# Key-value products of the recurrent layers written back into TensorE's bank

### What is the reference?

```
def step(s, rkvw):                       # s: [b, 32 heads, 8, 8]
    r_t, k_t, v_t, w_t = rkvw            # each [b, 32 heads, 8]
    a = k_t[..., :, None] * v_t[..., None, :]
    out = jnp.einsum('bhi,bhij->bhj', r_t, u * a + s)
    s = a + w_t[..., :, None] * s
    return (s, out)
_, out = jax.lax.scan(step, s0, rkvw)    # over the 56 steps
```

### What does the change do?

The ring `kv` in SBUF goes. The product writes its result into the bank from which it read the broadcast, and the scan takes it from there. A semaphore of its own (`kv`) tells the scan that the product is done. The bank is given back by the scan: where `room` waited for the product of a broadcast, it waits for its scan (`state`). The product's wait for the scan three units back goes with the ring. No instruction is added, removed or moved on any engine; line numbers behind the first edit fall by one.

```
@@ tiles and semaphores of rwkv
-        kv = sb("kv", [P, 3, N])
...
-        used = {n: sem(n + "_used") for n in PRODUCTS}
+        used = {n: sem(n + "_used") for n in PRODUCTS if n != "vb"}
...
-                 "sx2a sx2b kk x2 dec_w g_th summed").split()
+                 "sx2a sx2b kk x2 dec_w g_th summed kv").split()
@@ TensorE, room(unit)
                     if before[unit]:
                         name, i, c = before[unit]
-                        pe.wait_ge(used[name], PRODUCTS[name] * c + i + 1)
+                        read = s["state"] if name == "vb" else used[name]
+                        pe.wait_ge(read, PRODUCTS[name] * c + i + 1)
@@ VectorE, scan(c)
                             dve.wait_ge(made["vb"], 16 * c + i + 1)
-                            if i >= 3:
-                                dve.wait_ge(s["state"], 16 * c + i - 2)
-                            dve.tensor_tensor(by_batch(kv[:, i % 3]), kt[:, k, :, 0:L],
-                                              by_batch(ps[:, bank["vb", i, c], 0:N]), ALU.mult).then_inc(used["vb"], 1)
+                            kv = ps[:, bank["vb", i, c], 0:N]
+                            dve.tensor_tensor(by_batch(kv), kt[:, k, :, 0:L], by_batch(kv), ALU.mult)\
+                               .then_inc(s["kv"], 1)
                         if i >= 1:
                             m = i - 1
                             k = m // HS
-                            dve.wait_ge(used["vb"], 16 * c + m + 1)
+                            dve.wait_ge(s["kv"], 16 * c + m + 1)
                             if m >= 3:
                                 dve.wait_ge(s["rs"], 16 * c + m - 2)
-                            dve.tensor_tensor_scan(state[:, m % 3], w[:, k], kv[:, m % 3], 0.0, ALU.mult, ALU.add)\
+                            dve.tensor_tensor_scan(state[:, m % 3], w[:, k], ps[:, bank["vb", m, c], 0:N], 0.0, ALU.mult, ALU.add)\
                                .then_inc(s["state"], 1)
```

### What did one profiled run look like?

How to read it: one execution, slowest core, us unless ns; L and a number is a source line. 1 busy time by engine, 2 the same in 40 slices (tenths; PEclk the granted TensorE clock), 3 DMA queues, 4 the chain that set the end, 5 groups by cost and what they waited for, 6 DMA issues and landing times. The chain is left out here.

```text
span 3262.3 us, 63509 instructions
## 1 busy us (share of the span) xinstructions
PE 2860.0 (88%) x18753; PEld 1510.2 (46%) x18753; DVE 2025.3 (62%) x4196; ACT 1415.0 (43%) x3023; POOL 657.0 (20%) x482
## 2 busy tenths in 40 slices
PE   6899999999999999999868888799999997888885
PEld 3344444444444444444334444466666654544443
DVE  4667776776767677677457787344444441168775
ACT  2255555555555555555612221254444443222221
POOL 4221122122112212212023333000000001033331
PEclk8799999999999999999978999799999998899997
DMA  7332433343343333334010000111110100100000
GB/s 211 107 108 75 121 108 94 103 120 102 83 122 108 86 111 111 92 101 102 16 63 1 1 1 1 54 28 34 27 34 27 34 15 29 60 1 6 6 1 12
DMA packets 117234, 205.16 MB, mean 63 GB/s; under 512 B 39765, under 2 KB 84546, under 8 KB 116546
## 3 DMA queue, kind: packets, MB, share of 16 engines
q1 hardware_dynamic: 115010, 198.32, 21.1%
q10 hardware_dynamic: 1920, 2.75, 0.4%
HBM read 156.09 MB, written 44.59 MB: 62 GB/s over the span
## 5 line engine op out<-in xcount | busy, mean ns | idle before, releaser
L596 DVE CUSTOM_DVE_ANT_0 masked<-ps_a,mask 112x750 f32<-112x750 f32 x1024 | 941.8, 936 | 383.4 <-PE ps_a L483 360.0
L556 ACT ACTIVATE probs<-ps_a 128x448 f32<-128x448 f32 (+1 forms) x1536 | 743.2, 542 | 552.7 <-PE ps_a L449 545.4
L483 PE MATMUL ps_a<-ks,q_row 96*112 96x375 bf16 x2048 | 528.3, 341 | 54.1 <-DVE part_max L596 34.9
L449 PE MATMUL ps_a<-q_sc,ks 99*128 99x448 bf16 (+1 forms) x1536 | 451.0, 359 | 52.6 <-ACT probs L556 30.9
L469 PE MATMUL ps_a<-probs,vp 128*32 128x224 f32 x6144 | 381.7, 367 | 1.2 <-ACT probs L556 0.9
L483 PEld LDWEIGHTS ps_a<-ks,q_row 96*112 96x112 bf16 x2048 | 219.9, 132 | 325.4 <-issue 266.6
L2037 DVE CUSTOM_DVE_ANT_0 f_masked<-ps_c,f_mp 112x432 f32<-112x432 f32 x256 | 145.5, 605 | 221.2 <-PE ps_c L1889 218.7
L449 PEld LDWEIGHTS ps_a<-q_sc,ks 99*128 99x128 bf16 (+1 forms) x1536 | 132.3, 100 | 287.1 <-issue 238.4
L236 POOL CAST k_piece<-kv_t 64x1500 bf16<-64x1500 f32 x32 | 45.6, 1426 | 1044.1 <-ACT kv_t L228 1044.1
L469 PEld LDWEIGHTS ps_a<-probs,vp 128*32 128x32 f32 x6144 | 164.6, 111 | 160.3 <-ACT probs L556 60.2
L215 PE MATMUL ps_a<-ctx_t,wkv 128*128 128x375 f32 x512 | 197.3, 511 | 18.6 <-DMA ctx_t<-in_ctx_t 8.5
(11 more groups left out here) (283 smaller groups left out, 3977.6 us busy)
## 6 DMA issues: line engine op xcount, KB each, us to landing
ctx_t<-in_ctx_t SPq DMA_DIRECT2D x32, 1500.0 KB, 8.9
ks<-k_scr SPq DMA_DIRECT2D x64, 562.5 KB, 5.2
mask<-in_mask SPq DMA_DIRECT2D x64, 328.1 KB, 5.5
k_scr<-k_piece SPq DMA_DIRECT2D x64, 281.2 KB, 6.6
k_scr<-k_piece SPq DMA_DIRECT2D x64, 187.5 KB, 6.8
f_context<-in_ctx_t SPq DMA_DIRECT2D x32, 375.0 KB, 3.1
k_scr<-k_piece SPq DMA_DIRECT2D x64, 93.8 KB, 7.1
q_row<-q_scr SPq DMA_DIRECT2D x64, 84.0 KB, 4.4
```

The lines of the kernel that those rows point to most:

```text
L449: mm = pe.matmul(out, ks[par][:, j, at], q_sc[par][:, j], start=True, stop=not with_mask)
L483: mm = pe.matmul(ps[0:2 * L, bank + i, 0:SC], q_row[which][:, j, h, gp * 2 * L:(gp + 1) * 2 * L], ks[which][0:SROWS, j, at], start=True, s ...
L556: act.activation(probs[t % 2][0:n, i], ps[0:n, k % SCORE_BANKS, 0:PW] .rearrange("p (h n) -> p h n", h=2), ACT.Exp).then_inc(probs_done, 1)
L596: dve.tensor_tensor_reduce(out=masked[:, u % 2], in0=two_banks(bank, 2 * L), in1=in_two(mask[which][:, c * SU:(c + 1) * SU]), scale=1.0, s ...
```

### What were the times without the change?

| | |
|---|---|
| three timed runs | 3254.81, 3260.69, 3263.27 us; median 3260.69 |
| the profiled execution's span | 3262.3 us (its time around the span isn't listed) |
| TensorE busy in it | 2860.0 us, 88% |
| VectorE busy | 2025.3 us, 62% |
| POOL busy | 657.0 us, 20% |
| layer b's scan stages | from about 1693 to 2026 us, four chunks |
| layer d's scan stages | from about 2881 to 3202 us, four chunks |

### Did it help?

Change in run time: -0.9%.

The changed kernel takes 3227.69 us (median of four runs, 3225.08 to 3235.98); the kernel before took 3261.98 us beside it (four runs, 3254.81 to 3264.92). The ratio is 0.991, with a 95% interval of 0.989 to 0.9929. The forecast started from 3260.69 us; the ratio puts the changed kernel at 3231.3 us on that base, just inside the range.

The account below looks back on a forecast made before the run. It took VectorE's scans, stalled by POOL, to bound parts of layers b and d's scan stages, TensorE others; 9.8 + 6.2 + 1.8 + 3.8 = 21.6 us off 3260.7, other terms zero, gives 3239.1 us, range 3230 to 3256.

Parts of the forecast that it names:

- Term 1, its mechanism: Layers b and d: scans with two SBUF operands stall until POOL finishes; the bank operand ends this, at most 30.7 us.
- Rival (c): The stall isn't from the second SBUF operand and scans go on standing still: no change, 3260 us; chance 0.05.
- Term 1, the first chunks: First chunks of layers b and d: all stalled scans lie on VectorE's path; gain 3.9 + 5.9 = 9.8 us.
- Term 1, layer b's middle chunks: Layer b's second and third chunk: TensorE waits for VectorE before unit 11, excess on the path; 3.1 each, 6.2 us.
- Term 1, layer d's middle chunks: Layer d's second and third chunk: TensorE leads up to unit 8, two scans gain behind it; 0.9 each, 1.8 us.
- Term 1, the last chunks: Last chunks of both layers: VectorE leads from unit 13, 1.27 us plus POOL's 0.65; 1.9 each, 3.8 us.
- Term 1, behind the last scan: End of each last chunk: POOL's last two read-out products no longer held up, 2.91 us to 2.26, gain 0.65 us.
- The prediction's first paragraph: Whole kernel: only the eight scan stages of layers b and d, some 370 us, can change; nothing outside them.
- Term 2: TensorE's bank reuse now waits for the scan: zero cost, upper bound 0.5 us in each of six chunks, 3 us.
- Term 3: Product writing to and scan reading from the bank: zero price taken, on 72 products on the path.
- rivals (a) and (b): Bank write dear: (a) half pace, 3272 us, chance 0.06; (b) 0.1 to 0.3 us a product, 3250 us, chance 0.12.
- Rival (d): TensorE's waits eat more, or its clock falls in other places: half the gain, 3250 us; chance 0.07.

Follow-up runs that it names:

- experiment 4: Kernel before, POOL's read-out product cut to 8 of its 448 columns, outputs of both recurrent layers not computed; 3198.64 us, ratio 0.9814.
- experiment 3: Kernel before, bank given back by the scan instead of the product, ring kv staying in SBUF; 3256.88 us, ratio 0.9991.
- first pair of traces: First profiles of kernel before and changed kernel, spans 3262.3 and 3234.0 us; the second pair reruns both unedited, medians 3254.8 (one run) and 3228.16 us.
- experiment 7: Changed kernel with cv, the head output's first instruction, issued at unit 10, the rest staying at unit 12; 3219.86 us, ratio 0.9872.
- experiments 4 and 5: POOL's read-out product cut to 8 of 448 columns, in the kernel before (3198.64 us, ratio 0.9814) and in the changed kernel (3193.02 us, 0.9795).
- experiment 8: Changed kernel with both rv moved to unit 8 and cv moved to unit 10; 3200.16 us, ratio 0.9815.

### Why was the prediction right, and where it was short?

**Term 1, its mechanism.** Right. The scans stood still behind POOL's read-outs (experiments 4 and 3), and the second SBUF operand was what exposed them: a scan with the bank as one operand runs through a POOL instruction in 1.08 us. The Trainium skill's page "SBUF — State Buffer", section "Who interferes with whom", says the same in general: VectorE has two pairs of ports into SBUF, of which GpSimd shares one as an exclusive lock. This trace agrees, with 1.73 us for a scan beside POOL and 1.08 once the operand is out of SBUF. Rival (c) is out.

**Term 1, the first chunks.** The whole of the stall was forecast to reach the end, 3.9 and 5.9 us; measured are 4.98 and 5.17. TensorE's pause before unit 13, 5.26 us in the earlier trace rows, is 2.81 now:

```profile
2888.67 0.59 PE L952 MATMUL ps_d<-d_s,d_ident 128*128 128x8 f32 x2 [2.81 <-DVE d_cv L1189]
```

The step holds. The difference of about a microsecond up and down is TensorE's clock behind the pause: in layer b it ran two slow pairs there before and one now, in layer d one before and two now, and VectorE's waits behind the pause went from 3.4 to 2.0 us and from 2.6 to 3.4.

**Term 1, layer b's middle chunks.** 3.1 forecast, 3.26 and 3.48 measured; each of the two has as many slow pairs after the change as before in this pair of traces.

**Term 1, layer d's middle chunks.** 0.9 forecast; -0.38 and 0.92 in the first pair of traces, 0.92 and 2.05 in the second, within the 1.3 us that a trace varies. Slow pairs make the difference: where a chunk has two before and after, the third in the first pair of traces and the second in the other, the gain is 0.92 us, the forecast's 0.9. The third chunk's two, before and then after:

```profile
3094.17 1.81 PE L954 MATMUL ps_d<-d_vt,d_vsel 128*128 128x440 f32 x2
...
3097.56 1.81 PE L954 MATMUL ps_d<-d_vt,d_vsel 128*128 128x440 f32 x2
```

```profile
3072.66 1.81 PE L954 MATMUL ps_d<-d_vt,d_vsel 128*128 128x440 f32 x2
...
3076.04 1.81 PE L954 MATMUL ps_d<-d_vt,d_vsel 128*128 128x440 f32 x2
```

The first part of the step is borne out row by row. The wait before unit 8 was 1.14 us in the earlier trace rows and has grown by 1.1; that before unit 5 was 2.04 and has grown by 0.8. From the changed kernel:

```profile
2960.31 0.63 DVE L1217 TENSOR_TENSOR ps_d<-d_kt,ps_d 128x448 f32<-128x448 f32 x1 [2.85 <-PE ps_d L954]
...
2969.30 0.63 DVE L1217 TENSOR_TENSOR ps_d<-d_kt,ps_d 128x448 f32<-128x448 f32 x1 [2.23 <-PE ps_d L954]
...
2983.13 0.63 DVE L1217 TENSOR_TENSOR ps_d<-d_kt,ps_d 128x448 f32<-128x448 f32 x1 [1.70 <-PE ps_d L954]
```

The second part, 0.9 us saved behind unit 8, was taken back in the second chunk of the first pair of traces by the third of these waits. TensorE, behind its pause for `rv`, ran two slow pairs; in that trace of the kernel before it ran one there. First the changed kernel's units 11 and 12, then those of the kernel before:

```profile
2977.45 0.59 PE L952 MATMUL ps_d<-d_s,d_ident 128*128 128x8 f32 x2 [3.25 <-DVE d_rv L1200]
2977.89 1.81 PE L954 MATMUL ps_d<-d_vt,d_vsel 128*128 128x440 f32 x2
...
2981.28 1.81 PE L954 MATMUL ps_d<-d_vt,d_vsel 128*128 128x440 f32 x2
```

```profile
2999.68 0.98 PE L954 MATMUL ps_d<-d_vt,d_vsel 128*128 128x440 f32 x2
...
3001.98 1.81 PE L954 MATMUL ps_d<-d_vt,d_vsel 128*128 128x440 f32 x2
```

**Term 1, the last chunks.** This is the term that was mis-sized. 1.9 us each were forecast; 2.83 and 2.70 came inside the stages alone. The forecast counted the scans from unit 13 on and left TensorE's clock where it was. In layer d of the kernel before, TensorE waited 1.68 us before unit 11 and ran unit 12 at the lower level, for which VectorE waited 1.11 us; in the changed kernel the pause is 1.54 us, the clock doesn't fall, and the wait is gone. The same holds in experiment 4, without the change: its last chunks have no slow pair and take 37.84 and 37.85 us, so this part goes with the stall and not with the bank. Unit 12's broadcast in layer d, before and after:

```profile
3189.96 1.81 PE L954 MATMUL ps_d<-d_vt,d_vsel 128*128 128x440 f32 x2
```

```profile
3165.92 0.98 PE L954 MATMUL ps_d<-d_vt,d_vsel 128*128 128x440 f32 x2
```

That the pause is shorter isn't the reason by itself: in the last chunks of experiment 7 TensorE waits 2.07 us at this place, and unit 12 is not slow. Layer b's, units 11 and 12:

```profile
1993.37 0.39 PE L952 MATMUL ps_b<-b_s,b_ident 128*128 128x8 f32 x2 [2.07 <-DVE b_rv L1203]
...
1995.33 0.98 PE L954 MATMUL ps_b<-b_vt,b_vsel 128*128 128x440 f32 x2
```

Why the clock stays up there is not shown.

**Term 1, behind the last scan.** 0.65 us were forecast from POOL's last two read-outs, 2.91 us in the earlier trace rows against 2.26. They take 2.21 us, as forecast. From the end of the last scan to the first `yo` behind the sums it was 3.12 us in layer b before and is 2.43 now: 0.69 us, the forecast's step. In layer d it was 4.31 and is 2.43, 1.9 us less, because the four sums that wait for the read-outs ran at the lower level of the clock before (granted clock 0.50) and don't now (1.00). Layer d before, then after:

```profile
3202.49 3.30 PE L995 MATMUL ps_d<-d_rs,d_osel 128*128 128x448 f32 x4 [1.84 <-POOL d_rs L1366]
```

```profile
3174.74 2.21 POOL L1365 TENSOR_TENSOR d_rs<-d_rt,d_state 128x448 f32<-128x448 f32 x2 [0.37 <-DVE d_state L1225]
...
3175.92 2.11 PE L995 MATMUL ps_d<-d_rs,d_osel 128*128 128x448 f32 x4 [0.48 <-POOL d_rs L1365]
```

That is 1.2 us for the four sums. The pause ahead of them doesn't decide their clock by itself either: layer b's four sums in the kernel before have the same pause and the upper level.

```profile
2025.83 2.11 PE L995 MATMUL ps_b<-b_rs,b_osel 128*128 128x448 f32 x4 [1.83 <-POOL b_rs L1366]
```

The rest of the shorter end (2.4 us in one pair of traces, 4.2 in the other) is not explained by the scans: the output projection (line 902) takes 6.50 us before and 6.47 or 5.10 after, at a granted clock of 0.56 and 0.56 or 0.72. The prediction's first paragraph, by which nothing outside the scan stages can change, was wrong in this, and its own last-chunk step already went beyond it.

**Term 2.** Zero forecast, nothing that can be told from zero measured (experiment 3). One wait goes against the reasoning that the scan asked for is over before TensorE arrives: the turned rows (`xt`) reuse a scan's bank, and TensorE waits for that scan once in each layer's first chunk, 0.95 and 0.85 us, longer than the "some tenths" allowed.

```profile
1720.20 0.63 PE L911 MATMUL ps_b<-b_ident,b_xhat 128*128 128x128 f32 x4 [0.95 <-DVE b_state L1225]
```

No cost of it shows: TensorE waits 2.81 us for `cv` directly behind it, and in experiment 3 that wait became shorter by about as much.

**Term 3.** Zero forecast, and no cost in the stages measured (experiments 4 and 5); rivals (a) and (b) are out. The Trainium skill's page "Perfetto Trace Analysis", section "Optimizing Scalar/DVE Operations", gives VectorE an overhead of about 60 ns on SBUF and 125 ns on PSUM, by an estimate 65 ns more for each product and scan. The trace doesn't agree: 13 ns in the product's duration, 621 against 608, and none in its pace; the scan takes 1.08 us with `kv` in SBUF, outside POOL's work, and with it in the bank. The product before, with its result in SBUF:

```profile
L1218 DVE TENSOR_TENSOR d_kv<-d_kt,ps_d 128x448 f32<-128x448 f32 x64 | 38.7, 608 | 24.0 <-PE ps_d L954 22.5 <-DVE x_nat L1205 0.6
```

**Rival (d)**, that the clock moves, was right in that and wrong about the sign: TensorE stays at its upper level in the last chunks and behind them, 1.1 us of VectorE's waiting in each last chunk and 1.2 us in layer d's last sums, and this is the best-supported part of what lies beyond the 21.6 us. The range's low end of 3230 was worked out as "all of the 30.7 us goes", as if scan time were all that could go; it had no room for the clock.

**What stays open.** The two pairs of traces differ by 28.3 and 33.8 us: in the stages 23.0 and 24.9, in the two stretches that begin with a layer's last scan 4.7 and 6.3, and the rest in the gaps between chunks and the start. The up to 9 us by which the stretch between the layers differs from trace to trace, in kernels that are equal there, isn't explained by any run; one trace beside another can't settle the last 3 us of the sum.

### What carries over to other kernels?

Where VectorE's instruction with two SBUF operands runs beside POOL, compare its duration inside and outside POOL's instructions; if it stands still there, a bank that is already held for its input can take the intermediate result, here at no price that the stages show, and the instruction then ran beside POOL undisturbed. Before such time is booked as gained, look at who waits for VectorE next: here part of the saved scan time ran into two pauses of TensorE, one behind the other, and moving the two instructions that end them (experiment 8) gave nearly as much again as the change. When a pause of TensorE becomes shorter or longer, price the matmuls behind it at both levels of its clock.

### What did the runs show of the hardware?

- VectorE can write a product over the operand that it reads from a bank: 619 to 621 ns for 128x448 against 607 to 608 with the result in SBUF, with the next instruction starting 0.52 us behind either way.
- Behind most of its pauses of 1.68 to 5.54 us for `rv` and `cv` TensorE ran one or two slow pairs, 1.81 us at a granted clock of 0.50 instead of 0.98 at 1.00. Behind 1.54 us in the last chunks it ran none, but none behind 2.07 us in experiment 7 either, so the length of the pause doesn't decide alone. Which pairs are hit differs between chunks of one execution: layer d's two middle chunks, with the same instructions, took 46.69 and 47.99 us in one trace of the kernel before.
- Moving either of two instructions gave 0 and 8 us, moving both 28 us: waits in a row hide each other.
